# One query and key projection per batch in attentions 2 and 3, spread to row groups by 0/1 products, with reordered first loads and a planner that ranks steps by the longest way to the end

## The diff under test

1. **Attention 2.** The q and k weights `wq2` and `wk2` are 128x128 now, and `b_qk` projects once per batch (two f32 products). ScalarE rounds q, k and the context's keys into `hi2` (`b_hi`), VectorE subtracts to get `lo2` (`b_lo`). A unit then copies rows to its row groups by `spread`: single-pass products of 32 rows with 0/1 weights `sel2`, two of 256 columns for q and two of 512 for k. ScalarE copies the results to `q2` and `k2` (`b_take`); `b_split` is gone.
2. **Attention 3.** `l_proj` runs once per batch (three f32 products), VectorE adds bias and masks (`l_tm`, twice 256 columns), ScalarE rounds, VectorE makes the low part and a mask row `mrow` (`l_lo`), and five single-pass products of 32 rows by 256 per `l_spread` (four per batch) put all in place. POOL's `n_mask` is gone.
3. **Loads.** The first context `ctxN` is loaded behind THIRD, the rows and `pli` count into the second group, `bias0` is a group by itself, `sel2` joins THIRD, and FOURTH is smaller by 640 KB. `p_casts` is split in `p_null`, `p_bias` and `p_casts`; `A.stat` for b over 0 has a stated need for the fourth group.
4. **The planner.** The hand-written ranks are gone. A step's rank is the longest way from it to the end (`longest_way_out`), durations, hops and EARLIER are new numbers.

```diff
-THIRD = [("tri", 2 * T), ("decay", 2 * T), ("iota", T), ("srow", 2), ("esum", 4 * 32), ("bias0", 8 * P),
-         ("nullv", H0 // 2 * P), ("wout0", H0 // 2 * D), ("sel0", H0 // 2 * P), ("wcT", D), ("a1", D), ("a2", D)]
+BIAS = [("bias0", 8 * P)]
+THIRD = [("tri", 2 * T), ("decay", 2 * T), ("iota", T), ("srow", 2), ("esum", 4 * 32),
+         ("nullv", H0 // 2 * P), ("wout0", H0 // 2 * D), ("sel0", H0 // 2 * P), ("sel2", 4 * P), ("wcT", D), ("a1", D), ("a2", D)]
...
-                put(("A.stat", b), DV, 0.95, at, ("A.apply", b - 1))
+                put(("A.stat", b), DV, 0.69, ("A.apply", b - 1), ("S.fourth",) if b else ())
...
+def longest_way_out(of, kinds):
...
+    for n in reversed(line):
+        s = of[n]
+        own = 1.0 if n[0] == "S.tile" else LOAD[s.engine] * s.us
+        s.left = own + max((hop + of[after].left for after, hop in behind.get(n, ())), default=0.0)
...
-            cost = t + PULL * (s.rank + EARLIER.get(s.name[0], 0))
+            cost = t + PULL * (EARLIER.get(s.name[0], 0) - s.left / 12)
...
+            def b_qk(b):
+                dst = fresh(("B.qk", b))
+                pe.wait_ge(S["C_xT"], 4 * b + 4)
+                mm(dst[:, 0:T], w["wk2"][:, :], xnTB[:, b % 2, :], start=True, stop=True)
+                mm(dst[:, T:2 * T], w["wq2"][:, :], xnTB[:, b % 2, :], start=True, stop=True, skip_group_check=True)\
+                    .then_inc(S["B_qk"], 1)
+
+            def spread(dst, weights, rows, kinds, cols):
+                for k, part in zip(kinds, (hi2, lo2)):
+                    m = mm(dst, weights[rows, k * P:(k + 1) * P], part[rows, cols], start=(part is hi2), stop=(part is lo2),
+                           skip_group_check=True)
+                return m
...
                 if q == 0:
-                    m = mm(dst[:, 0:T], w["wq2"][:, sl], xnTB[:, b % 2, :], start=True, stop=True)
+                    m = spread(dst[:, 0:T], sel2, rows, (0, 1), slice(2 * T, 3 * T))
                 else:
-                    mm(dst[:, 0:T], w["perm2"][:, sl], ctxT[:, b % NCT, 0, :], start=True, stop=True)
-                    m = mm(dst[:, T:2 * T], w["wk2"][:, sl], xnTB[:, b % 2, :], start=True, stop=True,
-                           skip_group_check=True)
+                    m = spread(dst[:, :], sel2, rows, (2, 3), slice(0, 2 * T))
...
+            def l_spread(u, q):
                 b, s = u // 2, 2 * (u % 2) + q
...
+                spread(dst[:, 0:T], sel3, rows, (0, 1), slice(0, T))
+                mm(dst[:, T:2 * T], sel3[rows, 4 * P:5 * P], mrow[rows, :], start=False, stop=False, skip_group_check=True)
+                for k, part in ((2, hi2), (3, lo2)):
+                    m = mm(dst[:, T:2 * T], sel3[rows, k * P:(k + 1) * P], part[rows, T:2 * T], start=False,
+                           stop=(k == 3), skip_group_check=True)
                 m.then_inc(S["B_pj"], 1)
```

More of the change, by code:

```diff
@@ new lines @@
+HOP = {"PE": 0.25, "ACT": 0.2, "DVE": 0.2, "POOL": 0.2, "SP": 0.0}
+LOAD = {"PE": 1.7, "ACT": 1.6, "DVE": 1.2, "POOL": 2, "SP": 1.0}
+PULL, SWITCH, TURN = 0.0218, 1, 0.1
+EARLIER = {"A.apply": -12, "A.fin": -1, "A.hi": 4, "A.mT": -4, "A.max": -2, "A.min": -8, "A.nneg": 4, "A.nulp": 0.5,
+           "A.oT": 4, "A.out": -0.5, "A.pn": -4, "A.rm": -0.5, "A.rr": -1.5, "A.rs": 2.5, "A.sel": -2, "A.sum": 2,
+           "A.tr": 3.5, "A.turn": 1.5, "A.value": 7.5, "A.vout": -10.5, "A.xT": 7.5, "A.xb": 3.5, "A.yrs": 6,
+           "A.yst": -1.5, "B.exp": -0.5, "B.hi": 7, "B.lo": 0.5, "B.mTr": -2, "B.oe": -6, "B.on": 7.5, "B.qk": -1,
+           "B.tb": 4, "B.tn": 2.5, "B.val": 1, "B.y": 5, "C.L1": -5, "C.ka": -6.5, "C.lb": 3, "C.lt": -0.5,
+           "C.rs": -8, "C.sh": -1, "C.stat": -0.5, "C.th": -18, "C.tr": -4, "C.v": 4, "C.v2e": -10.5, "C.x2": 0.5,
+           "C.xT": 0.5, "C.xb": -3, "C.xf": -2, "C.xk": 1, "C.xp": -6, "D.bd": 2, "D.dep": -0.5, "D.deps": 3,
+           "D.eq": -0.5, "D.gsel": 8, "D.hps": 5, "D.pb": -6, "D.pd": -3, "D.pdb": -1, "D.rp": -2, "D.ss": 0.5,
+           "F.acc": -11.5, "F.h": -6.5, "F.out": 6, "F.ty": 6, "G.add": -8, "L.exp": 9, "L.lo": 1, "L.mTr": 9,
+           "L.max": -2, "L.oe": -4, "L.ont": -3.5, "L.proj": -4, "L.score": 1, "L.spr": -0.5, "L.st": 1,
+           "L.take": 0.5, "L.tb": -10, "L.tm": -9, "L.tn": -2, "L.val": -0.5, "L.y": -1, "M.gl": -2, "M.h": -0.5,
+           "M.out": 5.5, "N.apply": 13.5, "N.rs": 8, "N.v3": -8.5, "N.vt": -4, "N.xT": -2, "N.xb": 6, "P.casts": -1,
+           "P.comb": 0.5, "P.copy": -0.5, "P.scale": 11, "R.bias": -3, "R.dl": -5, "R.gts": -3, "R.lg": 4,
+           "R.pos": 5.5, "R.put": -0.5, "R.rank": -6.5, "R.rs": -16, "R.slot": 8, "R.stat": 1, "R.tr": 0.5,
+           "R.xT": -2, "S.ctxN": -3.5, "S.ctxT": -8, "S.fill": -6, "S.first": -6, "S.fourth": -8, "S.last": -4,
+           "S.later": 4, "S.lrow": 1.5, "S.mask": 6.5, "S.out": -3.5, "S.second": 11, "S.third": 13, "S.tile": 8,
+           "X.xT": 16, "late": -2}
@@ new lines, in attention0 @@
+                put(("A.tr", b), PE, 0.45, ("A.apply", b), tiles=[(("A.tr", b), ("A.xT", b))])
+                put(("A.xT", b), AC, 0.3, ("A.tr", b), ("A.nulp", b - 2))
+                put(("A.null", b), PE, 0.55, ("A.xT", b), ("P.null",), tiles=[(("A.null", b), ("A.nneg", b))])
+                put(("A.nneg", b), DV, 0.34, ("A.null", b), ("A.min", 4 * b - 5))
+            put(("A.value", u), PE, 1.56, ("S.ctxT", b), ("S.first",), tiles=[(("A.value", u), ("A.vout", u))])
+            put(("A.vout", u), AC, 0.49, ("A.value", u), ("A.sum", u - 3))
@@ L373, in loads @@
-    put(("P.sums",), PE, 1.5, 0, ("P.casts",))
-    put(("P.copy",), AC, 0.3, 0, ("P.sums",))
-    put(("P.comb",), PE, 0.3, 0, ("P.copy",))
-    put(("P.scale",), DV, 1.5, 0, ("P.comb",))
+    put(("S.first",), SY, 9.0)
+    put(("S.second",), SY, 14.0)
+    put(("S.bias",), SY, 17.0)
+    put(("S.third",), SY, 26.0)
+    put(("S.fourth",), SY, 36.0)
+    put(("P.null",), DV, 2.5, ("S.second",))
+    put(("P.bias",), DV, 0.9, ("S.bias",), ("P.null",))
+    put(("P.casts",), DV, 4.6, ("S.third",), ("P.bias",))
@@ L377, in loads @@
+    put(("P.sums",), PE, 1.5, ("S.third",), ("P.null",))
+    put(("P.copy",), AC, 0.3, ("P.sums",))
+    put(("P.comb",), PE, 0.3, ("P.copy",))
+    put(("P.scale",), DV, 1, ("P.comb",), ("P.casts",))
     for j in range(NCT, 2 * B):
```

716 lines of the change are left out of this document (337 added, 379 removed).

## The program it belongs to

```
x = x + attn0(ln(x), ctx)       # 16 heads of 64, one null key, projection to 1024 and back, layernorm
x = x + ffn0(ln(x))             # token shift, sigmoid gate, squared relu
x = x + depool(ln(x), ctx)      # rmsnorm, one 128x128 product, a decaying sum over patches
x = x + tanh(ln(x) W a1 a2 + b)
x = x + attn2(ln(x), ctx)       # 16 heads of 8; the context gives 256 further keys and values
x = x + experts2(ln(x))         # 8 gated experts of width 512, two per token
x = x + attn3(ctx, ln(x), mask) # 8 heads of 16, queries from x, keys and values from ctx, masked
x = x + experts3(ln(x))         # 8 experts of width 256 and a shared one, all computed
```

```
qkv = (x @ w_qkv.T)                 # attention 2: q, k, v; extra_k = context[..., :128]
k = concat([extra_k, k])            # 512 keys
attn = softmax((q * scale) @ k.T)
src_trans = (ctx @ W_src.T + b_src) * src_mask      # attention 3
tgt_trans = (x @ W_tgt.T + b_tgt) * tgt_mask
scores = where(src_mask == 0, -inf, q @ k.T / sqrt(16))
```

## Where the time went without the edit

| | |
|---|---|
| Three runs | 1273.15, 1273.94, 1274.98 us |
| Median | 1273.94 us |
| The profiled execution | 1268.87 us |
| Its span, first to last instruction | 1267.1 us, mean granted clock 0.952 |
| PE products / weight loads | 1140.4 us (90%) / 854.1 us (67%) |
| VectorE / ScalarE / POOL | 785.3 us (62%) / 653.6 us (52%) / 235.1 us (19%) |
| DMA | 72.10 MB, mean 57 GB/s |
| Chain that ended last | PE 18%, DMA 2%, the rest under 1% each |

### One profiled run, no edit

How to read it: one execution, slowest core, us unless ns; L and a number is a source line. 1 busy time by engine, 2 the same in 40 slices (tenths; PEclk the granted TensorE clock), 3 DMA queues, 4 the chain that set the end, 5 groups by cost and what they waited for, 6 DMA issues and landing times. The chain is left out here.

```text
span 1267.1 us, 25808 instructions
## 1 busy us (share of the span) xinstructions
PE 1140.4 (90%) x9156; PEld 854.1 (67%) x9156; DVE 785.3 (62%) x1914; ACT 653.6 (52%) x1398; POOL 235.1 (19%) x352
## 2 busy tenths in 40 slices
PE   0599999999999999999899798988778999999998
PEld 0488786776767766776665587754557878777776
DVE  0446677676767776777677556556675554787421
ACT  0144445455555465554355456755335676378633
POOL 0000221110011011002410130033250102631233
PEclk9899999999999999999899799976778999999999
DMA  8400000000000000000000355730016662000000
GB/s 289 131 1 1 1 10 2 18 1 10 10 2 18 2 2 18 1 2 26 27 1 10 132 175 188 230 108 25 12 50 214 216 200 79 24 10 2 10 1 17
DMA packets 42749, 72.10 MB, mean 57 GB/s; under 512 B 6976, under 2 KB 30080, under 8 KB 42112
## 3 DMA queue, kind: packets, MB, share of 16 engines
q1 hardware_dynamic: 40576, 66.25, 16.2%
q0 software_dynamic: 2048, 4.20, 1.2%
HBM read 61.06 MB, written 9.18 MB: 55 GB/s over the span
## 5 line engine op out<-in xcount | busy, mean ns | idle before, releaser
L1855 DVE TENSOR_REDUCE nm_sb<-bank 128x1 f32<-128x512 f32 x256 | 162.5, 683 | 42.9 <-PE bank L1040 40.8
L1481 ACT ACTIVATE pb_sb<-bank 128x512 f32<-128x512 f32 x256 | 136.2, 601 | 49.0 <-PE bank L1059 44.2
L1685 DVE TENSOR_REDUCE raw_sb<-bank 128x2 f32<-128x512 f32 x128 | 81.3, 683 | 39.6 <-PE bank L855 37.7
L2110 POOL TENSOR_SCALAR rt_sb<-mv_sb 128x2 f32<-128x2 f32 (+1 forms) x64 | 12.3, 192 | 478.4 <-DVE mv_sb L1789 140.8
L1169 PE MATMUL bank<-xgT_sb,stream_sb 128*128 128x128 f32 x736 | 97.5, 279 | 0.2 <-ACT yt_sb L1537 0.2
L1370 ACT ACTIVATE pb_sb<-bank 128x512 f32<-128x512 f32 x128 | 67.7, 600 | 47.9 <-PE bank L883 47.7
L1169 PEld LDWEIGHTS bank<-xgT_sb,stream_sb 128*128 128x128 f32 x736 | 90.5, 195 | 1.9 <-issue 0.6
L1286 PEld LDWEIGHTS bank<-fw_sb,hb_sb 128*128 128x128 f32 x576 | 74.3, 193 | 24.6 <-issue 22.5
L1976 DVE SCALAR_TENSOR_TENSOR hb_sb<-bank,stream_sb,gl_sb 128x128 f32<-128x128 f32 x184 | 54.9, 345 | 52.7 <-ACT gl_sb L1529 52.2
L1590 ACT ACTIVATE hb_sb<-bank,fb_sb 128x512 f32<-128x512 f32 x72 | 49.4, 687 | 67.2 <-PE bank L1278 64.1
L1073 PE MATMUL bank<-pb_sb,v_sb 128*32 128x256 f32 x1024 | 76.1, 419 | 3.5 <-ACT pb_sb L1481 3.5
(11 more groups left out here) (304 smaller groups left out, 2554.7 us busy)
## 6 DMA issues: line engine op xcount, KB each, us to landing
stream_sb<-in_experts SPq DMA_DIRECT2D x46, 772.0 KB, 5.3
ctxT_sb<-in_ctxT SPq DMA_DIRECT2D x16, 256.0 KB, 3.0
slots_in<-on_sb SPq DMA_DIRECT2D x2, 1472.0 KB, 9.4
xg_sb<-slots_in SPq DMA_DIRECT2D x46, 64.0 KB, 3.1
...
```

What stands on the lines that cost most here:

```text
L1481: f(pb2[:, n % 3, c, :], tile(("B.st", u, m_, c))[:, :], ACT.Exp, scale=SC2).then_inc(S["B_p"], 1)
L1685: v.tensor_reduce(raw[:, u % 2, :, QUAD[2 * q + c]], tile(("A.score", u, q, c))[:, :].rearrange("p (i t) -> p i t", i=TT), AX.X, ALU.max, ...
L1855: v.tensor_reduce(nm[:, u % 2, n % 2, at:at + 1], tile(("B.score", u, n, c))[:, :], AX.X, ALU.max, negate=True).then_inc(S["B_mx"], 1)
```

## Forecast, written ahead of the run

PE bounds 71 to 560 us; of 175 us lost elsewhere, the start and the hole between the tiles' halves hold 102. Terms -26.5 - 31 - 39 + 6 = -90.5 give 1178.4, plus 5.1 to the median: 1184, range 1152 to 1222.

## Measured

The kernel now needs 5.9% less time.

The changed kernel takes 1196.9 us (median of 5 runs, 1192.6 to 1207.3) against 1273.9 (5 runs, 1270.5 to 1278.5): ratio 0.9406, 95% interval 0.9381 to 0.9432. Forecast were 1184 in a range of 1152 to 1222. The gain is 77 us where the sum said 90.5. The profiled execution happens to be the slowest of the five, 1207.3 us with a span of 1205.5, so between the two profiles only 61.6 us lie. Medians and ranges here are over all executions of a kernel; a ratio leaves out those that took over 1.5% more than its fastest, which only happened in full_height_beside (four of six).

What follows compares the result with a forecast made beforehand.

Steps and rivals of the forecast that it cites:

- Start: 0 to 71 us: earlier loads and split casts bring the first exponent product to 29 us from 71.3; -31 us.
- Products: Attentions 2 and 3: fewer f32 projections (83.2 us removed), spreads added at near-row prices; net -26.5 us.
- near 57 us: Sign: PE's products of both attentions' projections and spreads take near 57 us in place of 83.
- Engines beside PE: VectorE, ScalarE and POOL work changes lie beside PE's products; 0 us.
- Hole: Between the two halves of the tiles: 14 tiles cover the 39 us chain, 14 of 53 us loss stay; -39 us.
- New stretch: Attention 2's 17 units between attention 0 and the tiles: 120 us of PE work take 126; +6 us.
- 0.95 or more: Sign: granted clock in the stretch with 17 units; at 0.7 rival 2 is true.
- 1: Rival: VectorE and ScalarE clear the banks too slowly in attention 2's new stretch; 21 us more, 1205; chance 0.12.
- 2: Rival: new stretch's units wait for round trips, PE idles, clock falls; 112 us more, 1296; chance 0.05.
- 3: Rival: the hole stays, moved to before the first tile or to the gathers; +39, 1223; chance 0.07.
- 4: Rival: start gains half, VectorE's list blocking on the third or fourth load group; +16, 1200; chance 0.08.
- 5: Rival: only the products change, new order loses elsewhere what start and hole win; 1248; chance 0.03.

Runs made afterwards that it cites:

- full_height_beside: Changed kernel plus one 128-row by 256-column bf16 product ahead of each score product of attention 2's last 12 units: 1266.0 us, ratio 0.9813.
- the products at the turns: Changed kernel plus two 128-row by 256-column f32 products ahead of the maxima's transpose in each of attention 2's last 12 units: 1194.7 us, ratio 0.9387.

## Review

### Why the prediction was right, and where its sum was off

- **Start, -31:** right, -32.4 by itself. The load that is late next, VectorE's chain behind it and the 11 us kept back all held.
- **Products, -26.5:** the price of a spread was near (20.1 for 21.8 when doubled), and PE's work fell even more than forecast, 33 to 36 us (the doubled spreads cost 15 of work for 21.8, so the spreads of both attentions, priced at 39, some 28: an estimate that gives -38). The sign "near 57 us" can't be read by line: side by side, the spreads' durations add up to 92 us. What failed is the step that took every us at full clock: 21 to 25 us came back as clock. That the removed full-height f32 products had kept it up is shown in kind by the products at the turns and not in size. Net -22.3 in the new order, -10.7 in the old.
- **Engines beside PE, 0:** nothing speaks against it; VectorE's 69 us less gained nothing that the runs could separate.
- **Hole, -39:** 66 us lie between second positions and first tile of the second half, forecast over 40; PE is idle in them 66.0 - 60.0 = 6.0, forecast under 8; loss 14, as kept. But the 53 us were read wrongly. The prediction put them down to the chain of 39 us. Split where that chain starts, the stretch of the kernel before reads:

```profile
825.00:915.50 90.50, 71.51 (x491) 44.59 (x490) 52.07 (x138) 43.87 (x89) 26.11 (x34) 0.72 0.16 49
915.50:954.60 39.10, 32.16 (x210) 23.38 (x207) 28.00 (x72) 16.68 (x37) 19.39 (x22) 0.78 0.25 76
```

  Only 39.1 - 32.16 x 0.78 = 14 us were lost in the chain, and 39 ahead of it, 32 of them in 835 to 900, where attention 2's last units stood at the lower clock. The chain's stretch lost 14 before and loses 14 now. Cover for the chain alone could not win the other 39; the units carried their loss along, to 640 to 720. And the sentence that the first half's gathers "have the second half's tiles beside them" counted the tiles as cover and never asked what the gathers do to the tiles. Behind 834 us 23 us are lost in 46: the store behind the last weights' load, VectorE's list blocked on gathered rows with the tiles' steps behind, and ScalarE's stalls during POOL's series. Edits there gave 9.1, 11.5 and (with the gathers' index left out) 31.5 us.
- **New stretch, +6:** a miss as large. From the last product of attention 0 (560.1) to the first tile (720.3) it took 160 us where 126 were forecast for 17 units; 640 to 720 alone lost 36. PE was supplied, 75.7 busy of 80, so the efficiency of 0.95 for busy time was right; the clock of "0.95 or more" was 1.00 to 640 and then 0.58. The trace before had shown these units at 0.63, with PE busy all the time in 840 to 850; the sum took them at full clock.
- **Rivals:** 1 fell (VectorE busy 49.75 of 80, ScalarE 44.19, in the slow stretch). 2 named the right symptom, half clock, and the right rows, for the wrong reason: PE hardly waited for a round trip; by the 120 us of work forecast it kept 120/160 = 0.75, above its point of 0.56. 3 came true in part, at the gathers. 4 and 5 fell.
- **Sum:** start, order, products were -31, -33, -26.5. Along one path the runs give -32.4, -21.4, -22.3, along the other -32.4, -32.9 (last), -10.7: order and products share 11 us. Together -76 on either path. The two profiles show less order in it: in windows of 10 us PE's work is 1092.4 before and 1054.7 after, the start's loss 51 and 14, and all other loss 123 and 136, +13 where the sum had -33. Of these 46 us, some 15 are chance, since the profiled executions lie 5.1 below and 10.4 above their medians; the rest is near the 21 to 25 that came back as clock. PE's busy share in the middle third, 402 to 804, is 386.8/402 = 0.96.

The sign and the range held because the start was read rightly and PE's work fell by more than the sum said. The order's 33 us came out at 21 or 33 although its two terms were both far off, and mostly as clock: that is luck. The sum was 13.5 us too hopeful because it priced work at one clock and checked new cover only in one direction.
